# One block for projection, routing and experts, with eight shared units ahead of the first expert

## The diff under test

Projection, routing and experts become one block with one set of tiles, so no block boundary stands between them. GpSimd loads the shared weights, one piece ahead, between the scatters of the tiles and makes their lower parts; one raw buffer for them and one for z remain of two. The shared part of the first four tiles (eight units, "lead") runs on TensorE between the last projection and the first expert, mixed with the routing of the last two tiles. The 64 experts and the other 24 shared units follow in four bodies of 22 units in the order "eeseeseeees", twice.

```diff
-def project_and_route(nc, z_dram, w_o, gate_w, x_rows, sums_dram, x1T_parts, gathered_x):
+def route_and_experts(nc, z_dram, w_o, gate_w, x_rows, w13, w2, s13, s2, sums_dram, x1T_parts, gathered_x):
...
+    FIRST = 4
+    LEAD = FIRST * SHARED_PARTS
+    BODIES = 4
+    NE = EXPERTS // BODIES
+    NST = (TILES - FIRST) // BODIES
+    NS = NST * SHARED_PARTS
+    PATTERN = "eeseeeseees" * 2
+    UNITS = [(kind, PATTERN[:u].count(kind)) for u, kind in enumerate(PATTERN)]
+    assert PATTERN.count("e") == NE and PATTERN.count("s") == NS
+    NU = len(UNITS)
...
+    EARLY = [q for q in range(NQ) if pieces[q][0] >= NE]
+    assert EARLY == list(range(EARLY[0], NQ))
+
+    LEAD_SPLITS = {4: EARLY[0:2], 5: EARLY[2:4], 6: EARLY[4:5]}
+    LATE_SPLITS = EARLY[5:]
...
+        s_raw = sb("s_raw", [P, 2 * INTER])
...
+            z_raw = sb("z_raw", [P, HEADS, P], stack=first)
...
+            def load_shared(k):
+                half, p = k // NP, k % NP
+                if k:
+                    pool.wait_ge(s_lo, k)
+                pool.dma_start(s_raw_of(p), weights(s13[half:half + 1], s2[half:half + 1], p)).then_inc(s_in, 16)
+
+            def split_shared(k):
+                half, p = k // NP, k % NP
+                pool.wait_ge(s_hi, k + 1)
+                nc.gpsimd.tensor_tensor(dst_of(1, half, p, s_up, s_down), s_raw_of(p),
+                                        dst_of(0, half, p, s_up, s_down).bitcast(F32), ALU.subtract).then_inc(s_lo, 1)
+
+            def scatter(k):
+                wait_apart(pool, waited, placed, done(0, k))
+                for n in range(TOPK):
+                    nc.gpsimd.indirect_dma_start(
+                        flat, bass.IndirectOffsetOnAxis(ap=slot[:, k % 2, n:n + 1], axis=0), x1[:, k % NB], None,
+                        bounds_check=last_slot, oob_is_err=False).then_inc(moved, 16)
+                pool.wait_ge(moved, done(0, k, 16 * TOPK))
+                pool.sem_inc(rows_left, 1)
+
+            AHEAD = 3
+            load_shared(0)
+            for k in range(AHEAD):
+                split_shared(k)
+                load_shared(k + 1)
+            for k in range(TILES):
+                scatter(k)
+                if k + AHEAD < SHARED_PARTS * NP:
+                    split_shared(k + AHEAD)
+                if k + AHEAD + 1 < SHARED_PARTS * NP:
+                    load_shared(k + AHEAD + 1)
+
+            for t in range(FIRST):
+                pool.wait_ge(x1_stored[t % NB], 16 * (t // NB + 1))
+                if t >= 2:
+                    wait_apart(pool, ys_free, ys_stored[t % 2], 16 * (t // 2))
+                wait_apart(pool, waited4, ys_read, t + 1)
+                pool.dma_start(sums_dram[t * P:(t + 1) * P], ys_sb[:, t % 2], accum_op=ALU.add
+                               ).then_inc(ys_stored[t % 2], 16)
+            for n in range(NB):
+                pool.wait_ge(x1_stored[n], 16 * TILES // NB)
+            for n in range(2):
+                wait_apart(pool, ys_free, ys_stored[n], 16 * FIRST // 2)
...
+                sp.dma_start(z_raw[:], z_dram[bass.ds(i * NB + k, 1)].rearrange("a p h n -> (a p) h n")
+                             ).then_inc(z_in, 16)
...
-                    sp.wait_ge(z_lo, done(i, k))
+                    sp.wait_ge(z_lo, done(i, k + 1))
                     load_z(i, k + 2)
...
+            sp.wait_ge(out_ready, done(0, TILES - 1))
+            for q in EARLY:
+                load_piece(pieces[q][0] - NE, q)
+            store_x1(0, TILES - 1)
+            sp.wait_ge(t_stored[0], 32 * 2)
+            sp.wait_ge(up_ready, lead_unit(1) + 1)
+            load_tile(2, 0)
+            store_parts(0, TILES - 1)
+            sp.wait_ge(t_stored[1], 32 * 2)
+            sp.wait_ge(up_ready, lead_unit(3) + 1)
+            load_tile(3, 1)
+            sp.wait_ge(rows_left, TILES)
+            sp.dma_start(rows_in[:, 0], gathered_x[0]).then_inc(rows_loaded[0], 16)
...
+            def split_shared(k):
+                half, p = k // NP, k % NP
+                act.wait_ge(s_in, 16 * (k + 1))
+                if half:
+                    act.wait_ge(wo_split, HEADS // GROUP)
+                nc.scalar.activation(dst_of(0, half, p, s_up, s_down), s_raw_of(p), ACT.Copy).then_inc(s_hi, 1)
...
+            root(0, TILES - 1)
+            lead_silu(0)
+            lead_silu(1)
+            turned_x1(0, TILES - 1)
+            lead_turned(0)
+            exponentials(0, TILES - 2)
+            lead_silu(2)
+            lead_turned(1)
+            exponentials(0, TILES - 1)
+            lead_silu(3)
+            lead_turned(2)
+            for v in range(4, LEAD):
+                for q in LEAD_SPLITS.get(v, ()):
+                    split_first(q)
+                lead_silu(v)
+                lead_turned(v - 1)
+            body(0, True)
+            with act.Fori(1, BODIES) as i:
+                body(i, False)
...
+            def lead_up(v):
+                t, half = v // 2, v % 2
+                pe.wait_ge(h_ready, lead_unit(v) - 1)
+                pe.wait_ge(sT_loaded[t % 2], 32 * (t // 2 + 1))
+                pe.wait_ge(s_lo, NP * half + DT)
+                for k in range(2):
+                    if v == 0:
+
+                        pe.wait_ge(out_read, done(0, TILES - 2 + k))
+                    mark = products(h_ps[v % 2], [sT[:, t % 2, m] for m in range(2)], s_up[half], k)
+                mark.then_inc(up_ready, 1)
...
+            lead_up(0)
+            lead_up(1)
+            turn_x1(0, TILES - 1)
+            lead_turn_h(0)
+            lead_up(2)
+            counts(0, TILES - 2)
+            logits(0, TILES - 1)
+            lead_down(0)
+            lead_turn_h(1)
+            lead_up(3)
+            lead_down(1)
+            counts(0, TILES - 1)
+            lead_turn_h(2)
+            for v in range(4, LEAD):
+                lead_up(v)
+                lead_down(v - 2)
+                lead_turn_h(v - 1)
+            lead_down(LEAD - 2)
...
+            normalise(0, TILES - 1)
+            lead_multiply(0)
+            choose(0, TILES - 2)
+            split_x1T(0, TILES - 1)
+            lead_multiply(1)
+            lead_turned(0)
+            route_gates(0, TILES - 2)
+            places(0, TILES - 2)
+            lead_multiply(2)
+            lead_turned(1)
+            choose(0, TILES - 1)
+            route_gates(0, TILES - 1)
+            places(0, TILES - 1)
+            lead_result(0)
+            lead_multiply(3)
+            lead_turned(2)
+            for v in range(4, LEAD):
+                for q in LEAD_SPLITS.get(v, ()):
+                    split_piece(-1, q)
+                lead_multiply(v)
+                lead_turned(v - 1)
+                if v % 2:
+                    lead_result(v // 2 - 1)
...
-def experts(nc, gathered_x, x1T_parts, w13, w2, s13, s2, sums_dram):
...
-        BODIES = 8
-        NE = EXPERTS // BODIES
-        NS = TILES * SHARED_PARTS // BODIES
-        UNITS = [("s", u // 3) if u % 3 == 2 else ("e", 2 * (u // 3) + u % 3) for u in range(NE + NS)]
...
-            def load_shared(k):
-                half, p = k // NP, k % NP
-                if k >= 2:
-                    pool.wait_ge(s_lo, k - 1)
-                pool.dma_start(raw_of(s_raw, k % 2, p), weights(s13[half:half + 1], s2[half:half + 1], p)
-                               ).then_inc(s_in[k % 2], 16)
...
-            def split_shared(k):
-                half, p = k // NP, k % NP
-                act.wait_ge(s_in[k % 2], 16 * (k // 2) + 16)
-                nc.scalar.activation(dst_of(0, half, p, s_up, s_down), raw_of(s_raw, k % 2, p),
-                                     ACT.Copy).then_inc(s_hi, 1)
...
-            def split_shared(k):
-                half, p = k // NP, k % NP
-                dve.wait_ge(s_hi, k + 1)
-                nc.vector.tensor_tensor(dst_of(1, half, p, s_up, s_down), raw_of(s_raw, k % 2, p),
-                                        dst_of(0, half, p, s_up, s_down).bitcast(F32),
-                                        ALU.subtract).then_inc(s_lo, 1)
...
-    project_and_route(nc, z_dram, w_o, gate_w, x_rows, sums_dram, x1T_parts, gathered_x)
-    experts(nc, gathered_x, x1T_parts, w13, w2, s13, s2, sums_dram)
+    route_and_experts(nc, z_dram, w_o, gate_w, x_rows, w13, w2, s13, s2, sums_dram, x1T_parts, gathered_x)
```

More of the change, by code:

```diff
@@ L688, in _, with share, piece_at, tile_slot @@
             body(PAIRS - 1, True)
-def project_and_route(nc, z_dram, w_o, gate_w, x_rows, sums_dram, x1T_parts, gathered_x):
+def route_and_experts(nc, z_dram, w_o, gate_w, x_rows, w13, w2, s13, s2, sums_dram, x1T_parts, gathered_x):
     BIG = 1 << 20
+    LOOPS = TILES // NB - 2
+    GROUP = 2
+    LATE = (12, 14)
+    FIRST = 4
[8 more added lines that the diff above has]
+    NU = len(UNITS)
+    unit_of = {unit: u for u, unit in enumerate(UNITS)}
+    PIECES = [(2 * INTER, P)] * DT + [(DM, rows) for _, rows in INTER_TILES]
+    NP = len(PIECES)
+    IT = len(INTER_TILES)
+    UP, DOWN = range(DT), range(DT, NP)
```

(263 more changed lines are left out.)

812 lines of the change are left out of this document (305 added, 507 removed).

## What the kernel has to compute

```python
def attention(x, W_K, W_Q, W_V, W_O):      # 16 heads of 128, causal
    ...
    return jnp.einsum('df,bqf->bqd', W_O, z_flat)

def ffn(x):                                # xf: 2048 x 512
    logits = xf @ gate_w.T
    scores = jax.nn.softmax(logits, axis=-1)
    gate_vals, idx = jax.lax.top_k(scores, TOPK)
    ...                                    # place of each choice in its expert, at most 128
    xe = xpad[buf]                         # 64 x 128 x 512
    h = silu(einsum('ecd,eid->eci', xe, w1)) * einsum('ecd,eid->eci', xe, w3)
    ye = jnp.einsum('eci,edi->ecd', h, w2)
    ...
    z = silu(xf @ sw1.T) * (xf @ sw3.T) @ sw2.T
    return routed + z

x = layernorm(x + attention(x))
x = layernorm(x + ffn(x))
```

## Baseline

| | us |
|---|---|
| median of 3 runs | 2709.04 (2707.14 to 2712.65) |
| the profiled execution: its own time | 2708.81 |
| its span in the trace | 2707.1 |
| TensorE (PE) busy | 2489.2 (92%) |
| VectorE (DVE) busy | 1781.2 (66%) |
| ScalarE (ACT) busy | 1455.3 (54%) |
| GpSimd (POOL) busy | 252.2 (9%) |

### Its profile

How to read it: one execution, slowest core, us unless ns; L and a number is a source line. 1 busy time by engine, 2 the same in 40 slices (tenths; PEclk the granted TensorE clock), 3 DMA queues, 4 the chain that set the end, 5 groups by cost and what they waited for, 6 DMA issues and landing times. The chain is left out here.

```text
span 2707.1 us, 48261 instructions
## 1 busy us (share of the span) xinstructions
PE 2489.2 (92%) x14304; PEld 2153.1 (80%) x14304; DVE 1781.2 (66%) x3826; ACT 1455.3 (54%) x3250; POOL 252.2 (9%) x209
## 2 busy tenths in 40 slices
PE   6999999999999999999999999789458999999992
PEld 5888888888888888888888887677347999999992
DVE  4665665665566466466466566688647887787885
ACT  3554555555455455456456455443246766666662
POOL 0000000000000000000000000154411212121120
PEclk8999999999999999999999999899778999999996
DMA  6311311311311310320320210677277999999996
GB/s 241 120 54 41 120 48 47 116 48 51 116 48 46 106 62 18 109 88 15 105 95 15 87 64 8 238 248 252 87 241 228 299 292 275 291 294 270 298 294 184
DMA packets 177955, 382.89 MB, mean 141 GB/s; under 512 B 19673, under 2 KB 52569, under 8 KB 167456
## 3 DMA queue, kind: packets, MB, share of 16 engines
q1 hardware_dynamic: 155104, 333.12, 36.6%
q0 software_dynamic: 20288, 42.59, 6.9%
q10 hardware_dynamic: 2304, 4.20, 0.4%
HBM read 282.11 MB, written 106.35 MB: 143 GB/s over the span
## 5 line engine op out<-in xcount | busy, mean ns | idle before, releaser
L403 ACT ACTIVATE pT_hi<-turned 128x512 fp32r<-128x512 f32 (+3 forms) x640 | 331.0, 537 | 310.2 <-PE turned L626 309.0
L497 DVE TENSOR_TENSOR pT_lo<-turned,pT_hi 128x512 fp32r<-128x512 f32 (+3 forms) x640 | 376.6, 606 | 100.9 <-ACT pT_hi L403 100.3
L392 ACT ACTIVATE probs<-bank,neg_max 128x512 f32<-128x512 f32 (+3 forms) x640 | 396.0, 626 | 80.7 <-DVE neg_max L491 76.9
L483 DVE TENSOR_REDUCE max_part<-bank 128x1 f32<-128x512 f32 (+2 forms) x576 | 347.7, 622 | 107.9 <-PE bank L609 99.1
L596 PE MATMUL bank<-x_sb,w_hi 128*128 128x512 f32 x1024 | 327.9, 402 | 20.0 <-ACT ident_bf L367 13.5
L626 PE MATMUL turned<-ident,probs 128*128 128x128 f32 x2176 | 322.6, 275 | 19.7 <-issue 19.1
L626 PEld LDWEIGHTS turned<-ident,probs 128*128 128x128 f32 x2176 | 264.5, 141 | 65.0 <-issue 20.7
L641 PE MATMUL z_ps<-pT_hi,v_hi 128*128 128x512 f32 (+3 forms) x640 | 255.2, 399 | 15.7 <-DVE pT_lo L497 12.9
L1510 DVE TENSOR_TENSOR up_lo<-w_raw,up_hi 128x704 fp32r<-128x704 f32 x262 | 222.8, 889 | 56.1 <-ACT up_hi L1397 52.9
L609 PE MATMUL bank<-k_lo,q_hi 128*128 128x512 f32 (+2 forms) x640 | 254.0, 397 | 0.0
L609 PE MATMUL bank<-k_hi,q_hi 128*128 128x512 f32 (+2 forms) x640 | 250.3, 391 | 0.0
(11 more groups left out here) (177 smaller groups left out, 4972.1 us busy)
## 6 DMA issues: line engine op xcount, KB each, us to landing
w_raw<-in_w SPq DMA_DIRECT2D x262, 352.0 KB, 5.9
x_sb<-x_parts SPq DMA_DIRECT2D x62, 1024.0 KB, 6.1
w_raw<-in_w SPq DMA_DIRECT2D x128, 256.0 KB, 5.7
rows_in<-gathered_x SPq DMA_DIRECT2D x65, 263.5 KB, 5.5
gathered_x<-empty_row SPq DMA_DIRECT2D x64, 263.5 KB, 9.3
z_dram<-z_sb SPq DMA_DIRECT2D x64, 256.0 KB, 2.9
z_raw<-z_dram SPq DMA_DIRECT2D x16, 1024.0 KB, 6.5
w_raw<-in_w_qkv SPq DMA_DIRECT2D x32, 384.0 KB, 10.0
```

The costliest lines, as they stand in the source:

```text
L392: nc.scalar.activation(probs[:, u % 2, r, kc * CHUNK:kc * CHUNK + used], bank[:, job_at["s", h, c, r, kc] % BANKS, 0:used], ACT.Exp, bias= ...
L403: nc.scalar.activation(pT_sb[0][:, n % TURNS, lo_col:], turned[:, n % TURNS, lo_col:], ACT.Copy).then_inc(turn_hi, 1)
L483: nc.vector.reduce_max(max_part[:, row % ROWS, kc:kc + 1], bank[:, job % BANKS, 0:used], axis=AX_X).then_inc(part_done, 1)
L497: nc.vector.tensor_tensor(pT_sb[1][:, n % TURNS, lo_col:], turned[:, n % TURNS, lo_col:], pT_sb[0][:, n % TURNS, lo_col:].bitcast(F32), AL ...
```

## On the chip

New time over old: 0.983, so faster.

The kernel after takes 2662.03 us (median of 4 runs, 2659.13 to 2665.29), the kernel before 2709.94 us beside it: a ratio of 0.983 with a 95% interval of 0.9818 to 0.9843, 47.9 us less. The profiled execution took 2663.28 us, and its span is 2661.6 us, 45.5 us less than before.

The account below looks back on a forecast made before the run. The prediction took TensorE to set the pace in the steady expert stage, with a hole of waiting just before it. At most 81 us regained less 26 us of charges gave 55 us, so 2654 us, range 2615 to 2690.

Parts of the forecast that it names:

- The hole: TensorE between projection and expert stage: about 61 us of waiting from 1950 to 2050 us plus about 20 from 1900.
- the steady rate: TensorE in the steady expert stage, 2200 to 2400 us: 1157 matmuls, 5.785 per us, at full clock.
- The clock: TensorE's granted clock just before the steady expert stage: said to sink to 0.60, with no us charged.
- The lead and the first expert: Between projection and experts: 12 us for lead units waiting between routing steps on VectorE, 5 us for the first expert's start.
- The projection: Projection tiles: a charge of 4 us because their z tiles now have one raw buffer.
- GpSimd has room for the splits: GpSimd in the projection: it waits 96.1 us for VectorE over 16 tiles, 6.0 us for each.
- The single z buffer: Projection: one raw buffer for the z tiles, the reason given for a charge of 4 us.
- The expert stage: Expert stage: 5 us charged because 88 units carry all expert weights, with the DMA engines' share already at 0.95.
- The sum: Whole kernel: 81 us regained at most less 26 us of charges gives 55 us, all on the path to the end.
- The charges: Costs set against the gain: 12 us lead units, 5 first expert, 5 expert weights, 4 projection; 26 us in all.
- The way to a slower kernel: GpSimd split and single z buffer stretch all 16 projection tiles by 5 us or more, 80 us, ending at 2730; slower 0.10.

## Afterwards

### Why the prediction was right about the gain, and where two of its steps missed

**The main cause.** The kernel became 47.9 us faster because TensorE computes the shared part of four tiles while the last two tiles are routed and scattered. Before, 54.1 us passed between the last projection product and the first expert's, in which TensorE was busy for 5.4 us; after, the first shared product follows in 0.6 us. When the eight shared units had to wait until all rows were written, with all else kept, the kernel took 2697.89 us and not 2662.03: 35.9 us of the gain were back. The forecast argued this way, put 2654 us on it with a range of 2615 to 2690, and the time fell inside.

**The hole.** The forecast sized it at 81 us: 61 us from the matmuls that were missing between 1950 and 2050 us, and 20 us from the time in which TensorE was not busy between 1900 and 1950 us. Counted over the whole way to the last expert product, the kernel before lost 90.9 us against the steady rate (54.1 in the hole, 36.8 in the stage).

**The clock.** The forecast noted that the granted clock sank to 0.60 but gave it no term of its own. It is a part of the gain: before, while TensorE had little to do, the clock stood at 1.2 GHz (0.50 from 1932 to 1987 us), and it fell to that level again in the first units of the stage (0.82 from 2000 to 2030 us, 0.78 from 2030 to 2050 us). After, the last two stretches ran at 1.00, which is 2.4 GHz. How much of the 36.8 us is the clock and how much the waits was not separated.

**The lead and the first expert: charged 17 us, cost 7.0 us.** The 17 us were for units that wait between routing steps and for the start of the first expert. The eight units, with the routing of the last two tiles between them, took 56.8 us where 288 matmuls at the steady rate take 49.8 us, and the first expert's first product waited 1.5 us.

**The projection: charged 4 us, cost 13.4 us. This step failed.** The forecast said that GpSimd has room for the splits, since it waited 6.0 us per tile for VectorE. It had that room, but the price fell on VectorE, which paces the projection: the distance from tile to tile there (from the third to the last normalisation, 13 steps) grew from 14.20 to 15.05 us. The timelines of VectorE and of GpSimd in the kernel after show how (start, length in us, instruction):

```profile
1832.47 2.28 DVE L1614 TENSOR_TENSOR z_lo<-z_raw,z_hi 128x2048 fp32r<-128x2048 f32 x1
1834.67 2.05 DVE L1672 TENSOR_TENSOR pick_pos<-pick,ex 128x384 f32<-128x384 f32 x1
```

```profile
1833.08 3.22 POOL L1002 TENSOR_TENSOR s_up_lo<-s_raw,s_up_hi 128x704 fp32r<-128x704 f32 x1 [5.76 <-DMA gathered_x<-x,slot]
```

GpSimd's subtraction ran from 1833.08 to 1836.30 us and VectorE's product, which took 0.55 us on the mean before, lasted from 1834.67 until 1836.72. GpSimd's in turn took 3.22 us, where a later one took 1.66 us; VectorE's subtraction for z was still running when it began, until 1834.75 us. Four instructions of VectorE per tile grew by 0.95 us in all on the mean, which is about the growth of the tile. The Trainium skill, page "SBUF — State Buffer", section "SBUF: two separate sides", says that VectorE and GpSimd share one pair of ports by an exclusive lock that is held for a whole instruction, also against a VectorE instruction with two inputs in SBUF where GpSimd's reads SBUF. The trace agrees: 2.05 against 0.55 us for VectorE's product, 3.22 against 1.66 us for GpSimd's subtraction. With the subtractions taken off GpSimd the instruction was back at 550 ns, but the projection ended only 4.5 us earlier: the distance from tile to tile was 14.72 us, since the wait for a square root of ScalarE, which rounds the shared weights between the tiles, grew from 4.5 to 10.2 us (1740 to 1900 us). So the subtractions account for 4.5 us net of the 13.4. Of the rest, the first normalisation starts 1.9 us later than before (1722.44 against 1720.56 us); in the four kernels derived from this one it starts between 1721.05 and 1723.24 us, so part of that may be scatter. The single z buffer, which the forecast named as the reason of its charge, shows in no wait for z between 1740 and 1900 us.

**The expert stage: charged 5 us, lost 22.8 us. This step failed too, and in its reason.** The forecast feared the DMA engines, since fewer units carry the same weights. But ScalarE waited 2.4 us for weights in the stage, against 11.2 us before, at a DMA share that did rise (0.97 to 1.01 between 2100 and 2600 us, against 0.91 to 0.97). Two other things held TensorE up. One is the jump back at the end of a body of 22 units: VectorE stands still for 3.9 and 4.7 us behind it with nothing in the trace that it waits for, and TensorE waits 4.8 and 5.7 us. These are VectorE's first instructions behind the two jumps:

```profile
2305.50 0.42 DVE L1761 TENSOR_TENSOR hT_lo<-t_even,hT_hi 128x256 fp32r<-128x256 f32 x1 [3.85 <-issue]
2460.63 0.42 DVE L1761 TENSOR_TENSOR hT_lo<-t_even,hT_hi 128x256 fp32r<-128x256 f32 x1 [4.67 <-issue]
```

With the bodies written out VectorE's idle time is gone there, TensorE waits 1.5 us at the start of a body, and the kernel took 2648.33 us with a stage of 605.4 us in place of 614.7 us. The bodies of 12 units of the kernel before show no cost of a jump: their wait of 1.6 us is as long at the entry to the loop, where nothing jumps. The Trainium skill, page "Runtime: NRT & Kernel Launch", section "Instruction fetch mechanics", says that instructions are prefetched in sequence and that a taken branch to a page not at hand stalls until it is loaded. The idle 3.9 us after the jump agrees with it. The trace shows instructions being loaded around the jump (DMA queues, kind, packets, from 2296 to 2310 us; from 2350 to 2360 us, in the middle of a body, it is one packet):

```profile
q14 instruction: 8, 0.07, 1.6%
q8 instruction: 2, 0.03, 0.9%
```

For which engine they are it does not show, so that VectorE waits for such a load is not shown.

The other is the chain of result adds: GpSimd starts each add only when the one before has landed (a median of 7.1 us after its issue, where an expert's 40 matmuls take an estimated 6.9 us at the steady rate), and where experts stand close together ScalarE finds its result buffer still full. These are GpSimd's wait from 2000 to 2620 us (total us, times, longest) and that copy in the timeline of ScalarE in the kernel after:

```profile
POOL sums_dram L1050 <- DMA sums_dram<-y_sb,token: 232.9, 40, 8.3
```

```profile
2227.99 0.69 ACT L1320 ACTIVATE y_sb<-y_ps,gate 128x512 f32<-128x512 f32 x1 [6.61 <-DMA sums_dram<-y_sb,token]
```

With the results of odd experts added to a second table, so that neighbours need not wait for each other, that stall went (234 matmuls in place of 192 from 2200 to 2240 us) and the stage fell from 614.7 to 607.6 us; the total, 2653.31 us, can't be told from the kernel after with certainty.

The stall cost more than its wait, since the granted clock fell with it. From 2230 to 2236 us, during the second half of the wait of 5.0 us and behind it, it is 0.50 (1.2 GHz):

```profile
2230.00:2236.00 6.00, 3.83 (x14) 3.64 (x15) 5.97 (x15) 4.68 (x11) 1.92 (x2) 0.50 0.88 227
```

The 42 matmuls that the stretch from 2200 to 2240 us falls short of its like with two tables are 7.3 us at the steady rate, an estimate, against a wait of 5.0 us. The clock shows 0.50 likewise at the two jumps (2305.5 to 2311.5 us and 2459 to 2465 us).

**The sum.** The charges were 26 us and came to 7.6 (with 0.6 us of idle) + 22.8 + 13.4 + 1.6 = 45.4 us; the hole was 90.9 and not 81 us. The errors partly cancel, so it is partly luck that the sum came this near: 45.5 us less span against 55 us forecast. The way to a slower kernel, a projection longer by 80 us, did not come: it grew by 13.4 us.

**What stays open.** How the projection's 13.4 us divide beyond the 4.5 us of the subtractions, and which of the joined blocks and the new order gives the 10 us that stay without the overlap, was not measured by itself. In the stage the bodies written out saved 9.3 us and the second table 7.1 us, each alone; if the two add up, some 6 of the 22.8 us are left without a cause.

### What to carry to other kernels

Fill the hole in front of a dependent stage with work that does not depend on it, and size the gain by the matmuls missing against the steady rate, over the whole way until that rate is reached. Before moving elementwise work to an engine with idle time, ask what it shares with the engine that sets the pace: its wait time is not free room. When a stage is packed more densely, look for what was hidden by its slack, such as serial chains of stores and the jump at the end of a long loop body.

### What the runs showed of the hardware

At the start of a body behind a jump back TensorE waited 1.6 us with bodies of 12 units, no longer than at the entry to the loop, and 4.8 and 5.7 us with bodies of 22 units, where it waited 1.5 us with the bodies written out. A 128x704 subtraction on GpSimd took 1.66 us in one place and 3.22 us beside instructions of VectorE with two inputs in SBUF, while a product of 0.55 us on VectorE took 2.05 us behind it. In the second half of a wait of 5.0 us and behind it (2230 to 2236 us) the granted clock of TensorE was 0.50.
